# A graph transformer layer on one core: the attention codes before the graph layers, the first pair's maxima between the gathers

**Profile.** How to read it: one execution, slowest core, us unless ns; L and a number is a source line. 1 busy time by engine, 2 the same in 40 slices (tenths; PEclk the granted TensorE clock), 3 DMA queues, 4 the chain that set the end, 5 groups by cost and what they waited for, 6 DMA issues and landing times. The chain is left out here.

```text
span 1016.6 us, 12978 instructions
## 1 busy us (share of the span) xinstructions
PE 850.5 (84%) x4969; PEld 576.6 (57%) x4969; DVE 561.8 (55%) x889; ACT 278.6 (27%) x422; POOL 247.4 (24%) x196
## 2 busy tenths in 40 slices
PE   3658997998888677699898989499949999999992
PEld 2547886565477565433332323177745788777771
DVE  4739992221145656558585832145575555655576
ACT  2320000110144333355554657202130111010122
POOL 6000001111000000046675767563370000000014
PEclk9768997989988988889998989889979999999997
DMA  4000001000010000030000002020000101110002
GB/s 143 12 21 1 1 1 16 3 0 1 0 53 21 11 1 1 1 123 10 19 10 18 11 19 72 17 67 28 1 21 21 42 21 41 41 40 22 21 8 92
DMA packets 26163, 26.75 MB, mean 26 GB/s; under 512 B 9139, under 2 KB 17363, under 8 KB 26114
## 3 DMA queue, kind: packets, MB, share of 16 engines
q1 hardware_dynamic: 25394, 25.23, 8.3%
q10 hardware_dynamic: 720, 0.84, 0.3%
HBM read 20.81 MB, written 2.56 MB: 23 GB/s over the span
## 5 line engine op out<-in xcount | busy, mean ns | idle before, releaser
L1184 POOL TENSOR_TENSOR attention_both<-attention_prob 125x836 f32<-125x836 f32 x60 | 117.9, 1972 | 220.5 <-ACT attention_prob L1205 220.5
L1771 PE MATMUL finish_ps<-mixing_mixed_lo,whole_graph_hi 128*125 128x512 f32 x480 | 119.3, 401 | 24.9 <-DVE mixing_x_tiles L1565 12.6
L1205 ACT ACTIVATE attention_prob<-attention_ps,layer_inv_temp 125x836 f32<-125x836 f32 x120 | 114.8, 958 | 86.5 <-PE attention_ps L1290 82.8
L1771 PEld LDWEIGHTS finish_ps<-mixing_mixed_lo,whole_graph_hi 128*125 128x125 f32 x480 | 87.7, 188 | 56.0 <-issue 18.6
L1241 DVE TENSOR_REDUCE attention_part_max<-attention_ps 125x2 f32<-125x836 f32 x90 | 89.3, 1026 | 49.4 <-PE attention_ps L1326 49.4
L1302 PE MATMUL attention_ps<-attention_prob,whole_values 125*32 125x418 f32 x960 | 114.5, 550 | 0.9 <-ACT attention_prob L1205 0.7
L769 PE MATMUL graph_ps<-nodes_adj,nodes_projected 125*128 125x500 f32 (+1 forms) x240 | 85.5, 517 | 0.0
L1565 DVE SCALAR_TENSOR_TENSOR mixing_x_tiles<-finish_ps,finish_share,mixing_x_tiles 125x512 f32<-125x512 f32 x80 | 59.4, 748 | 43.3 <-PE finish_ps L1771 43.3
L1668 ACT ACTIVATE finish_affine<-finish_ps,finish_bias 128x500 f32<-128x500 f32 (+1 forms) x48 | 29.0, 609 | 192.7 <-PE finish_ps L1762 187.6
L1468 POOL TENSOR_TENSOR mixing_x_tiles<-mixing_x_tiles,whole_values 125x512 f32<-125x512 f32 x10 | 12.8, 1282 | 240.4 <-ACT mixing_x_tiles L1674 240.4
L1762 PE MATMUL finish_ps<-whole_q_codes,finish_w_hi 128*128 128x500 f32 (+1 forms) x192 | 67.8, 353 | 1.1 <-DVE mixing_x_tiles L1611 1.1
(11 more groups left out here) (292 smaller groups left out, 1549.2 us busy)
## 6 DMA issues: line engine op xcount, KB each, us to landing
finish_raw<-in_L_ffn_W SPq DMA_DIRECT2D x16, 512.0 KB, 3.8
attention_spread<-attention_inverse SPq DMA_DIRECT2D x96, 26.1 KB, 1.9
prelude_x_tiles<-in_x SPq DMA_DIRECT2D x5, 500.0 KB
mixing_x_tiles<-in_x SPq DMA_DIRECT2D x1, 2500.0 KB
out<-mixing_x_tiles SPq DMA_DIRECT2D x10, 250.0 KB
codes_raw<-in_L_mix_qkv_w SPq DMA_DIRECT2D x8, 256.0 KB, 2.6
prelude_raw<-in_L_mix_qkv_w SPq DMA_DIRECT2D x4, 256.0 KB, 6.8
attention_raw<-in_L_gnn_W SPq DMA_DIRECT2D x4, 256.0 KB, 4.3
```

The source lines that it names most:

```text
L1184: nc.gpsimd.tensor_tensor(both[:, b % 2, :, :], prob[:, 2 * b % 4, :, :], prob[:, 2 * b % 4 + 1, :, :], ALU.add).then_inc(s["both_ready"], 1)
L1205: nc.scalar.activation(prob[:, n % 4, :, :], ps[0:R, bank:bank + 2, 0:THIRD], ACT.Exp, scale=inv_temp[:, 0:1]).then_inc(s["prob_ready"], 1)
L1771: last = nc.tensor.matmul(ps[0:R, 6 + t % 2, :], h[:, k, at], w[:, k, :], start=(k == 0 and i == 0), stop=(k == k2 - 1 and i == 2))
```

**Timings so far.**

| what | value |
|---|---|
| measured time, median of 3 | 1019.03 us (1014.25 to 1020.82) |
| profiled execution, its own time | 1018.48 us |
| profiled execution, span | 1016.6 us |
| busy PE | 850.5 us (84%) |
| busy PEld (weight loads, overlap PE) | 576.6 us (57%) |
| busy DVE | 561.8 us (55%) |
| busy ACT | 278.6 us (27%) |
| busy POOL | 247.4 us (24%) |

**Computes.**

```python
xn = _layernorm(x, axis=-1)
# graph branch: three convolutions with D^-1/2 (A + I) D^-1/2, then a product with W4
x1 = relu(gcn(xn, W1, b1)); x2 = relu(gcn(x1, W2, b2)); x3 = relu(gcn(x2, W3, b3))
graph = concatenate([x1, x2, x3], axis=1) @ W4.T + b4           # 256 + 128 + 128 columns
# mixer branch: 8 heads of 64, queries and keys as weights over 16 centers per head
q, k, v = (xn @ qkv_w.T) split by heads
def splat_weights(tok):
    d2 = sum(tok ** 2) + c_sq - 2.0 * tok @ centers.T
    return exp(-d2 * inv_var) * eff_amps
logits = splat_weights(q) @ splat_weights(k).T / temp
mixer = (softmax(logits) @ v) @ out_w.T
x = x + graph + mixer
# 8 experts, computed densely, the best two weighted
x = x + _L0_ffn_ref(_layernorm(x), ...)
```

**Modification.** The constants of the splats and the first two turns of the query and key weights move from graph_and_splats and attention_codes into edges. attention_codes then runs ahead of the graph layers and has no maxima. The graph layers become graph_and_maxima: a gather goes strip by strip, and during the first two gathers one maximum follows every second product. The prelude turns through three banks instead of two, splits and projects tiles later, and loads half of its input tiles from ScalarE's queue.

```diff
 # prelude
-            return ps[:, t % 2, 0:blocks * R].rearrange("p (k n) -> p k n", n=R)
+            return ps[:, t % 3, 0:blocks * R].rearrange("p (k n) -> p k n", n=R)
...
-            for n in range(loads):
+            for n in range(0, loads, 2):
                 sp.dma_start(x_tiles[:, 2 * n:2 * n + 2, :], ...).then_inc(x_in[n], 16)
...
+            for n in range(1, loads, 2):
+                act.dma_start(x_tiles[:, 2 * n:2 * n + 2, :], ...).then_inc(x_in[n], 16)
...
-            for t in range(tiles + 2):
+            for t in range(tiles + 4):
                 if t < tiles:
                     stats_of(t)
                 if 1 <= t <= tiles:
                     scale_of(t - 1)
-                if t >= 2:
-                    low_of(t - 2)
-                if t == 1:
-                    split_w1()
+                if t >= 4:
+                    low_of(t - 4)
+                if t > tiles:
+                    v_low(t - tiles - 1)
...
 # edges, ScalarE
+            act.wait_ge(loaded, 16 * 26)
+            nc.scalar.activation(move_exp[:, :], move[:, :], ACT.Exp, scale=-1.0).then_inc(exps, 1)
+            nc.scalar.activation(scales[:, :], log_scale[:, :], ACT.Exp).then_inc(exps, 1)
+            nc.scalar.activation(amps[:, :], log_amp[:, :], ACT.Exp).then_inc(exps, 1)
             act.sem_inc(rows_out, 2)
...
+            for u in range(2):
+                act.wait_ge(w_turned, u + 1)
+                nc.scalar.copy(w_hi[:, u, :, :], turned(u)).then_inc(w_hi_ready, 1)
...
 # edges, VectorE, behind the loop over the rounds
             dve.sem_inc(adj_ready, 1)
+            move_centers()
+            for u in range(2):
+                dve.wait_ge(w_hi_ready, u + 1)
+                nc.vector.tensor_tensor(w_lo[:, u, :, :], turned(u), w_hi[:, u, :, :].bitcast(F32), ALU.subtract)
+            read_masks()
+            weigh_centers()
             dve.wait_ge(root_ready, 1)
             nc.vector.reciprocal(dinv[:, :], root[:, :])
...
 # attention_codes: turns 0 and 1, all maxima and the shift rows are gone
-                if first_max <= n <= last_max:
-                    maximum(2 * (n - first_max))
...
 # graph layers, TensorE
             def gather(n, m, done):
-                if done == 1:
-                    pe.wait_ge(dinv_row_ready, parts)
-                if done >= 2:
-                    pe.wait_ge(scaled_ready, parts * (done - 1))
-                for t in range(tiles):
-                    if m == 0:
-                        pe.wait_ge(rows_out, tiles * n + t + 1)
-                    for c, (x0, x1) in enumerate(chunks):
+                for c, (x0, x1) in enumerate(chunks):
+                    if done == 1:
+                        pe.wait_ge(dinv_row_ready, c + 1)
+                    if done >= 2:
+                        pe.wait_ge(scaled_ready, parts * (done - 2) + c + 1)
+                    for t in range(tiles):
+                        if m == 0 and c == 0:
+                            pe.wait_ge(rows_out, tiles * n + t + 1)
                         last = nc.tensor.matmul(ps[:, 3 * (done % 2) + c, 0:x1 - x0], projected[:, t, m * 128:(m + 1) * 128],
                                                 adj[0:R, t, x0:x1], start=(t == 0), stop=(t == tiles - 1))
-                last.then_inc(gathered, 1)
+                        if t == tiles - 1:
+                            last.then_inc(gathered, 1)
+                        if n == 0 and t % 2:
+                            maximum((parts * done + c) * per_chunk + t // 2)
+
+            def maximum(i):
+                t, c = divmod(i, 3)
+                if i:
+                    pe.wait_ge(max_free, i)
+                for h in range(2):
+                    last = nc.tensor.matmul(ps[0:R, 6 + h, 0:THIRD], q_codes[half_of(h), 0, t * R:(t + 1) * R],
+                                            k_codes[half_of(h), 0, key_starts[c]:key_starts[c] + THIRD], start=True, stop=True)
+                last.then_inc(max_done, 1)
...
 # graph layers, VectorE
-            scale(0)
-            move_centers()
-            scale(1)
-            read_masks()
+            for done in range(2):
+                for c in range(parts):
+                    for m in range(per_chunk):
+                        maximum((parts * done + c) * per_chunk + m)
+                    scale(done, c)
```

More of the change, by code:

```diff
@@ L184, in high_of, with v_high @@
                 nc.scalar.copy(x_hi[:, :, t * R:(t + 1) * R], turned_view(t)).then_inc(s["hi_ready"], 1)
+            def v_high(j):
+                act.wait_ge(s["v_turned"], j + 1)
+                nc.scalar.copy(v_half(v_hi, j), v_view(j)).then_inc(s["v_hi_ready"], 1)
             def rows_out(t):
                 act.wait_ge(s["projected"], t + 1)
-                nc.scalar.copy(projected[:, t, :], ps[0:R, 2 + t % 2, 0:hidden]).then_inc(s["rows_out"], 1)
+                nc.scalar.copy(projected[:, t, :], ps[0:R, 3 + t % 2, 0:hidden]).then_inc(s["rows_out"], 1)
             act.wait_ge(s["zeroed"], 3)
-            for t in range(tiles + 3):
+            for t in range(tiles + 6):
                 if t < tiles:
@@ L195, in _ @@
                     unit_of(t - 1)
[L196 to L202, removed]
+                if 3 <= t <= tiles + 2:
+                    high_of(t - 3)
+                if tiles <= t < tiles + blocks:
+                    v_high(t - tiles)
+                if t >= 6:
+                    rows_out(t - 6)
         @block.vector
@@ L339, in project, with v_turn @@
                     for m, (left, right) in enumerate(((x_hi, w1_hi), (x_hi, w1_lo), (x_lo, w1_hi))):
-                        last = nc.tensor.matmul(ps[0:R, 2 + t % 2, 0:hidden], left[:, k, at], right[:, k, :], start=(k == 0 and m == 0),
+                        last = nc.tensor.matmul(ps[0:R, 3 + t % 2, 0:hidden], left[:, k, at], right[:, k, :], start=(k == 0 and m == 0),
                                                 stop=(k == blocks - 1 and m == 2))
                 last.then_inc(s["projected"], 1)
[L344 to L361, removed]
+            def v_turn(j):
                 pe.wait_ge(raw_in[j % 2], 16 * (j // 2 + 1))
@@ L367, in _, with edges @@
                 last.then_inc(s["v_turned"], 1)
-def edges(nc, keys, group_of, group_col, rounds_i, ident, ones, adj, dinv, x_hi, x_lo, v_hi, v_lo, values):
+            pe.wait_ge(s["ident_ready"], 1)
+            for t in range(tiles + 4):
+                if t < tiles:
+                    turn(t)
+                if t >= 4:
+                    project(t - 4)
+                if t == 4:
+                    pe.wait_ge(s["nearest_ready"], 1)
+                    for c in range(2):
+                        last = nc.tensor.transpose(ps[0:windows, 7, c * rows_in:(c + 1) * rows_in], nearest[:, c, :], ident[0:rows_in, 0:rows_in])
+                    last.then_inc(s["nearest_turned"], 1)
+                if t == 7:
+                    pe.wait_ge(s["diag_ready"], 1)
+                    nc.tensor.matmul(ps[0:rows_in, 7, 256:256 + windows], ones[0:windows, 0:rows_in], first_diag[:, :], start=True,
+                                     stop=True, skip_group_check=True).then_inc(s["first_spread"], 1)
+                    pe.wait_ge(s["length_ready"], 1)
+                    nc.tensor.transpose(ps[0:1, 7, 384:384 + windows], length[:, :], ident[0:windows, 0:windows]).then_inc(s["length_turned"], 1)
+                if t in (7, 8):
+                    v_turn(t - 7)
+                if t in (tiles + 1, tiles + 2):
+                    v_turn(t - tiles + 1)
+def edges(nc, keys, group_of, group_col, rounds_i, ident, ones, adj, dinv, x_hi, x_lo, v_hi, v_lo, values, raw, w_hi, w_lo, a,
+          center_hi, center_lo, columns, part_mask, head_sum, inv_temp):
     n_nodes = adj.shape[2]
@@ L413, in edges, with turned @@
         root_ready = sem("root_ready")
+        cleared = sem("cleared")
+        loaded = sem("loaded")
+        exps = sem("exps")
+        step = sem("step")
+        centers_ready = sem("centers_ready")
+        centers_turned = sem("centers_turned")
+        masks_turned = sem("masks_turned")
+        masks_out = sem("masks_out")
+        halved = sem("halved")
+        raw_in = sem("raw_in")
+        w_turned = sem("w_turned")
+        w_hi_ready = sem("w_hi_ready")
         block = ctx.enter_context(nc.Block())
+        def turned(u):
+            return ps[:, 2 + u, :].rearrange("p (k n) -> p k n", n=128)
         @block.sync
         def _(sp):
+            for u in range(2):
+                sp.dma_start(raw[:, u, :], a["qkv_w"][width * u:width * u + PAIR, :]).then_inc(raw_in, 16)
+            sp.wait_ge(cleared, 1)
+            for h in range(2):
+                for r in range(3):
+                    rows = slice(CODES * h + splats * r, CODES * h + splats * (r + 1))
+                    own = slice(depth * h, depth * (h + 1))
+                    for to, name in ((base, "base_centers"), (delta, "center_deltas")):
```

(222 more changed lines are left out.)

468 lines of the change are left out of this document (131 added, 337 removed).

**After the run.** The edit saved 4.6% of the run time.

The kernel after takes 971.44 us (median of three, 971.02 to 971.55) against 1019.03 us: a ratio of 0.9541, interval 0.949 to 0.9593. The profiled execution has a span of 969.4 us, 47.2 us less than before.

| stretch | before, us | after, us | change |
|---|---|---|---|
| start to the first edge selection on VectorE | 69.1 | 69.2 | +0.1 |
| edges, to the end of the dinv reciprocal | 97.3 | 101.9 | +4.6 |
| codes | 148.3 | 86.2 | -62.0 |
| graph layers | 114.3 | 127.1 | +12.8 |
| last of these two stages to the first attention product | 3.3 | 0.8 | -2.5 |

The account below looks back on a forecast made before the run. The prediction took codes to be bound by the lockstep of maxima and the gathers by TensorE. Its terms, 59 (codes) - 8 (gathers) + 13 (first stage) - 10 (edges), gave 54 us faster, so 964 us, range 945 to 982.

Parts of the forecast that it names:

- The main cause, taking the maxima out of codes: Codes stage: fifteen steps with maxima run in lockstep; taking the maxima out returns about 15 x 3.6 = 54 us.
- turns and loads: Codes stage: the first weight turns, moved into the edges stage, return about 5 us more.
- The price of the maxima between the gathers: First two gathers: only TensorE's own work charged, 30 maxima x about 0.4 us = 12 us, plus 3 us turning shifts.
- The strips: Gathers: going by strips lets scaling and the following projection overlap, returning about 7 us.
- The first stage: Start of kernel: three banks and later splits remove most of VectorE's 14.1 us waits, value-weight turns overlap; about 13 us back.
- The stall in the edges stage: Edges: ScalarE waits for 26 splat loads before freeing the value banks; 9 us of stall plus 1 us in its tail.
- The strongest case against it: Gathers: lockstep follows at 3.6 us a maximum, load wait doubles, first stage returns nothing; about 1083 us; slower, chance 0.02.

**Why the prediction was right, and where its terms were off.**

The kernel fell from 1019.03 to 971.44 us because the row maxima left the steps of attention_codes (codes for short, 24 steps of which fifteen held two maxima each): those fifteen went from 7.21 to 3.34 us each, 58.1 us in all. One row maximum is two products on TensorE and a reduction on VectorE. The forecast was 964 us, from 945 to 982; the time came out inside the range, 7 us above the likeliest case, and the cause was the one forecast. The terms were less good than their sum.

- **The main cause, taking the maxima out of codes: right.** The forecast was 54 us from the steps, read from three of them, and 5 us from turns and loads; codes became 62.0 us shorter, 58.1 of it in the fifteen steps. Putting the maxima back there, out of the gathers and with every other part of the change left in, brought the kernel from 971.44 to 1004.18 us: the steps lost 56.4 us again, and the gathers regained 25.1. The forecast's mechanism was a lockstep, in which a maximum's products wait for the reduction of the one before while the next step's projection is queued behind them. Leaving out only the second maximum of each step in the kernel before, half of them, gave 968.37 us and steps of 3.92 us: the chain of two maxima in one step makes the price, and one maximum a step costs 0.58 us, no more than one between two full gather products.
- **The price of the maxima between the gathers: mechanism right, size too small.** The forecast charged 12 us for the products and 3 us for turning the shifts. In the trace a maximum and two gather products take 2.26 us, two products alone 1.68, so 0.58 us each; VectorE's 1.03 us reduction does fit beside two full gather products. In the last strip of a gather, half as wide, two products take only 0.84 us, the reduction outlasts them, and a maximum costs 0.74 us. That makes 19.0 us for the thirty. With the turning, the maxima cost 25.1 us (126.3 us of stage with them, 101.2 without). In the turning TensorE stood 3.32 us for VectorE, whose split of the shifts took 4.10 us, against 0.50 us with the maxima back in codes. The strips returned more than the 7 us forecast: without maxima the stage takes 101.2 us, where it took 113.5, though the splat constants left it too. Net +12.8 us, where +8 was forecast.
- **The first stage: this is the step that failed.** The forecast gave 13 us for the vanished waits of the splits and the overlapped turns of the value weights. The stage, read up to the first edge selection on VectorE, ended where it had, at 69.2 us for 69.1. The deeper pipeline did most of what was said of it, but two of the five input loads moved ahead of the edge indices and the first weights on ScalarE's queue. VectorE, whose next operation in order waits for those indices, stood for 9.00 us, and then 1.07 us more for the weights. With the loads put back on the sync queue and nothing else changed the kernel took 961.62 us and the stage ended at 59.2 us: 9.9 us earlier than in the kernel before, of the 13 forecast. The diff showed the new order of the queue; the forecast put its effect at nothing and never asked what stood behind the moved loads and who needs that first.
- **The stall in the edges stage: right place, too large.** Nine us were forecast because ScalarE waits for the splat loads before it frees the value banks. It waited 17.0 us, and TensorE lost 2.2 us of it: the loads had nearly landed when the value products came, 16 us after the start of the stage (67.9 to 84.1 us) and not 14. The stage is 4.6 us longer in all, where 10 was charged; the first four selections, 4.03 us in place of 2.57, are 1.5 us of that. The 17 us that the forecast gave the loads came true, but the row of DMA shares that it read them from does not show them: its bars run from 12 to 23, not to 26, which is 13.5 us.

The terms missed by 13 us (first stage) and 5 us (graph layers) one way, and by 5 us (edges), 3 us (codes) and 2.5 us (the start of attention) the other; that the sum missed by only 7 us is in part luck. The strongest case against it, that the lockstep follows the maxima into the gathers at 3.6 us each, did not come: they cost 0.58 and 0.74 us. The sum itself is off by one: 54 us from 1019.03 is 965 us.

**What to carry to other kernels.**

Price an interleaved side task by what its last part holds up in the engine's order, not by its work: two maxima a step cost 3.8 us here, one cost 0.6. Put such tasks between products that outlast their partner's reply, as here a 1.03 us reduction beside 1.68 us of gather. And when transfers move to another queue to start sooner, list everything that was on that queue, and which in-order engine will stand for it: here the source indices landed 17.3 us after their issue instead of 6.6, and the first weights 20.1 instead of 10.1.

**What the runs showed of the hardware that was not expected.**

The lockstep, two maxima in a step of codes that wait for one another, also cost clock. The windows of steps 8 to 22 (columns: stretch, length, busy us of PE, PEld, DVE, ACT and POOL with instructions, granted clock, DMA share, GB/s), with the maxima put back, and then with one maximum a step in the kernel before:

```profile
201.00:308.00 107.00, 78.75 (x333) 62.11 (x333) 62.43 (x96) 34.80 (x65) 0.00 (x0) 0.89 0.02 6
```

```profile
318.00:377.00 59.00, 59.00 (x305) 51.54 (x304) 47.16 (x81) 34.67 (x66) 0.00 (x0) 1.00 0.03 10
```

With TensorE idle for about two us in every step the mean granted clock is 0.89 of 2.4 GHz, with TensorE busy throughout it is 1.00. The same columns for two single steps with the maxima put back:

```profile
227.49:236.27 8.78, 6.71 (x20) 5.01 (x19) 4.00 (x6) 2.17 (x4) 0.00 (x0) 0.63 0.00 0
292.63:299.14 6.51, 4.45 (x23) 3.43 (x22) 4.00 (x6) 2.17 (x4) 0.00 (x0) 1.00 0.00 0
```

Ten of the fifteen steps have a clock of 0.98 to 1.00 and take about 6.5 us, the other five 0.63 to 0.79 and 7.7 to 8.8 us. A step at the full clock takes 6.51 us and the mean is 7.10, so about 15 x 0.6 = 9 us of the lockstep's price is time at the lower level, 1.2 GHz. The Trainium skill, "TensorE: Matmul & The Clock Gate", section "What's actually happening", says that the default state is throttled and that activity releases it; the two windows agree.

The split of the input loads over two queues traded one load for another: the first tile's statistics began at 10.49 us with two queues and at 9.64 us with one, those of the third tile, the first of the second load, at 13.58 us without a wait and at 14.67 us after a wait of 2.06 us. The Trainium skill, "DMA: Bandwidth & Descriptors", section "Issuing engines are not separate DMA queues", says that transfers started by different engines run on the same 16 DMA engines and interleave; these numbers agree.

A small operation of VectorE took many times its usual time beside GpSimd. The two operations that split the shifts (20 x 125 elements) took 1.17 and 2.93 us in the graph layers, beginning at 325.24 and 326.44 us; two operations of GpSimd ran there from 325.11 us for 1.22 us and from 326.42 us for 2.82 us. With the maxima back in codes, and GpSimd idle, they took 0.22 and 0.28 us. No run keeps all else equal, so that the one held up the other is likely but not shown.
